# Two attention rounds on eight cores: sparse tests placed earlier, and the order of two matmul pairs

**Trace summary.** One profiled execution on the slowest core, in us unless ns is written; L12 is line 12 of the kernel. 1 busy time (PEld: TensorE's weight loads), 2 busy tenths in 40 slices (PEclk: granted clock), 3 DMA queues, 4 the chain that ended last, 5 costly groups with the idle time before them and its releaser, 6 DMA issues. The chain is left out here.

```text
span 238.3 us, 4850 instructions; the slowest of 8 cores (234.2 to 238.3 us)
## 1 busy us (share of the span) xinstructions
PE 221.5 (93%) x1790; PEld 132.6 (56%) x1790; DVE 182.4 (77%) x398; ACT 146.8 (62%) x334; POOL 67.8 (28%) x206
## 2 busy tenths in 40 slices
PE   7899999999998899899989999999999998489995
PEld 2437666567754468532544545545556456367764
DVE  5489687677745369577999999999998999516766
ACT  2413675566666626365999999999999671230312
POOL 4200005100000030301536566565665720101240
PEclk9999999999999999999999999999999999758999
DMA  6930000000000000000000000000000000000000
GB/s 94 251 108 0 3 3 1 3 0 4 0 3 0 3 0 0 0 3 0 3 0 4 0 3 0 3 0 4 1 3 1 0 3 0 0 0 0 3 0 23
DMA packets 1655, 3.14 MB, mean 13 GB/s; under 512 B 352, under 2 KB 1248, under 8 KB 1632
## 3 DMA queue, kind: packets, MB, share of 16 engines
q1 hardware_dynamic: 1632, 2.83, 5.0%
HBM read 2.70 MB, written 0.13 MB: 12 GB/s over the span
## 5 line engine op out<-in xcount | busy, mean ns | idle before, releaser
L952 DVE TENSOR_REDUCE mpad<-sbank 128x2 f32<-128x1024 f32 x64 | 77.3, 1219 | 17.1 <-PE sbank L563 16.7
L794 ACT ACTIVATE pT<-low 128x512 f32<-128x512 f32 x122 | 67.0, 603 | 31.2 <-PE low L592 29.8
L592 PE MATMUL low<-qp,kx 32*128 32x256 f32 x488 | 79.0, 400 | 0.0
L563 PE MATMUL sbank<-kx,qm 32*128 32x512 f32 x256 | 72.3, 634 | 0.0
L592 PEld LDWEIGHTS low<-qp,kx 32*128 32x128 f32 x488 | 52.8, 184 | 6.6 <-ACT pT L794 2.4
L846 ACT ACTIVATE junk<-E,cand 128x512 bf16<-128x512 f32 x62 | 44.8, 738 | 0.2
L522 PE MATMUL sbank<-warm 128*128 128x512 bf16 x151 | 41.8, 392 | 2.4 <-POOL warm L411 1.4
L626 PE MATMUL pv<-pT,vp 128*32 128x256 f32 x512 | 34.1, 385 | 1.1 <-DVE ctxt L929 0.9
L563 PEld LDWEIGHTS sbank<-kx,qm 32*128 32x128 f32 x256 | 21.0, 183 | 21.0 <-issue 18.0
L522 PEld LDWEIGHTS sbank<-warm 128*128 128x128 bf16 x151 | 12.9, 100 | 23.1 <-issue 11.9
L626 PEld LDWEIGHTS pv<-pT,vp 128*32 128x32 f32 x512 | 13.5, 109 | 17.3 <-issue 9.4
(11 more groups left out here) (209 smaller groups left out, 272.6 us busy)
## 6 DMA issues: line engine op xcount, KB each, us to landing
w_B<-in_B SPq DMA_DIRECT2D x1, 896.0 KB, 11.1
row_pack<-in_rows SPq DMA_DIRECT2D x1, 704.0 KB, 8.8
w_A<-in_A SPq DMA_DIRECT2D x1, 576.0 KB, 9.7
x<-in_x SPq DMA_DIRECT2D x2, 128.0 KB, 3.5
w_first<-in_first SPq DMA_DIRECT2D x1, 206.0 KB, 5.8
out<-x_out SPq DMA_DIRECT2D x2, 64.0 KB, 1.6
colp<-in_colp SPq DMA_DIRECT2D x1, 0.5 KB, 10.9
own_at<-in_own_at SPq DMA_DIRECT2D x1, 1.0 KB, 9.9
```

Source lines behind the costliest of these rows:

```text
L563: last = pe.matmul(sbank[n % 2][:, c, :], qm[g][lines, tokens], kx[K_OF[g]][lines, :], start=True, stop=True)
L592: last = pe.matmul(st_bank(r, item)[:, kt % 2 * HALF:(kt % 2 + 1) * HALF], kx[K_OF[g]][lines, kt * P:(kt + 1) * P], qp[u % 2][lines, :], s ...
L794: act.activation(pT[u % 2][:, j, 2 * a:2 * a + 2, :], st_bank(r, n).rearrange("p (k q) -> p k q", q=HALF), ACT.Exp, scale=SCALE).then_inc( ...
L952: dve.tensor_reduce(lines[:, p % 2 * 2:p % 2 * 2 + 2, ONES_AT[g]], sbank[step % 2][:, :, :], AX.X, ALU.max, negate=True).then_inc(sem("max ...
```

**Timings so far.**

| | before |
|---|---|
| device time, median of 3 | 240.84 us (240.3 to 241.13) |
| the profiled execution | 240.05 us, span of its slowest core 238.3 us |
| TensorE matmul busy | 221.5 us, 93% |
| VectorE busy | 182.4 us, 77% |
| ScalarE busy | 146.8 us, 62% |
| GpSimd busy | 67.8 us, 28% |
| VectorE row maxima (L952), 64 | 77.3 us, mean 1219 ns |
| ScalarE exponentials (L794), 122 records | 67.0 us, mean 603 ns |
| ScalarE tests (L846), 62 | 44.8 us, mean 738 ns |
| VectorE best-of-eight (L978), 24, and replacement (L976), 24 | 15.3 and 16.0 us |

**Computes.**

```python
x = x + attn_a(layernorm(x))      # circulant Q, K, V, 16 heads, softmax(Q K^T * 8**-0.5) V   ("first round")
x = x + ffn(layernorm(x))         # routed: the best half of the tokens
x = x + attn_b(layernorm(x))      # "second round": dense attention and a sparse one
x = x + ffn(layernorm(x))
# the sparse part of attn_b
QK = einsum('bqr,bkr->bqk', Q, K) / sqrt(64)
aw = softmax(QK, axis=-1)
topv, topi = top_k(aw, int(s * 0.2))          # 102 of 512 for each query
sparse_attn = zeros_like(aw).at[..., topi].set(topv)
sparse_attn = sparse_attn / (sum(sparse_attn) + 1e-9)
sparse_output = sparse_attn @ V
fused = sig * dense_output + (1 - sig) * sparse_output
```

**Change tried.** In the second round the tests n = 0 and 1 of both tiles move to step 1, ahead of the piece `sparse_scores` 0, whose part on ScalarE is the exponentials of the other two tiles. The other tests keep their steps. The first best-of-eight piece goes from step 4 to step 2; the 26 pieces are spread over steps 2 to 35 instead of 4 to 35. In the first round TensorE issues the transposed pair of a step before the score pair; in the second round that order stays.

```diff
-FIRST_TOP, LAST_TOP = 4, 37
+FIRST_TOP, LAST_TOP = 2, 37
 FIRST_TEST, LAST_TEST = 1, 35
+FRONT_TESTS = 2
...
         def sparse_sides():
 
-            out = {1: [("sparse_scores", 0)], VALUES_IN: [("project_v", "B"), ("sparse_v", "B")], BIAS_IN: [("bias", "B")]}
+            out = {VALUES_IN: [("project_v", "B"), ("sparse_v", "B")], BIAS_IN: [("bias", "B")]}
+            for n in range(FRONT_TESTS):
+                for b in BITS:
+                    out.setdefault(FIRST_TEST, []).extend([("test", (n, b)), ("level", (n, b))])
+            out[FIRST_TEST].append(("sparse_scores", 0))
             for n in range(TOP_PIECES):
                 step = FIRST_TOP + n * (LAST_TOP - FIRST_TOP) // TOP_PIECES
                 out.setdefault(step, []).append(("top", n))
-            for n in range(TESTS):
+            for n in range(FRONT_TESTS, TESTS):
                 for b in BITS:
                     step = FIRST_TEST + (2 * n + b) * (LAST_TEST - FIRST_TEST) // (2 * TESTS)
                     out.setdefault(step, []).append(("test", (n, b)))
...
             def core(r, step):
+                if r == 0:
+                    for n in transposed(r, step):
+                        st_pair(r, n)
                 if step < PAIRS:
                     s_pair(r, step)
                 elif r and step > PAIRS + 1:
                     pe.wait_ge(sem("max_done"), 2 * PAIRS)
                     keep_warm(wide[3], WARM["end"])
-                for n in transposed(r, step):
-                    st_pair(r, n)
+                if r:
+                    for n in transposed(r, step):
+                        st_pair(r, n)
                 if step in TURN_AT:
                     turns(r, TURN_AT[step])
```

**After the run.** Change in run time: +1.2%.

With the change the kernel takes 243.09 us (median of 4, 240.59 to 243.54) where before takes 240.57 us (median of 4; the table above has the first three): a ratio of 1.0121, 95% interval 1.0079 to 1.0163. It is slower. Ratios here leave out executions in which one die (four of the eight cores) lay over 1% behind the other at a lower clock, and cores or executions called comparable are those without the lower clock over 100 us and more that whole dies show in some executions. For the kernel with the change the ratio rests on two of its four executions, 243.46 and 243.54 us; the other two took 240.59 and 242.73 us. Over all four the mean is 242.58 us, 2.0 us or 0.8% above before's 240.59. So 1.2% may be too much, and two executions that lie 0.1 us apart make its interval look surer than it is.

A forecast was written before the change was run, and what follows sets the result against it. The prediction took VectorE and ScalarE as nearly full in the second round (9.80 and 9.64 of 10 us). First round -0.4 us plus second round +0.2 us gave -0.2 us, rounded to 240.6 us, range 238.9 to 242.0.

The forecast's parts named there:

- the side that had been given 0.28: Whole kernel: the outcome slower, chance 0.28, against faster 0.35 and same 0.37.
- TensorE's share in the delay of the second round's opening: Second round's opening: TensorE's value projections and first transposed pair move about 2 us later with VectorE's addition.
- The delay itself: Second round's opening: two best-of-eight pieces (1.27 and about 1.4 us) ahead of VectorE's addition make it about 2 us later.
- The first round: Transposed pair issued before the score pair finishes 0.05 to 0.1 us sooner in each of 6 or 7 units, -0.4 us.
- Four threshold tests in ScalarE's gap of 3.67 us: Second round's opening: four tests of 0.77 us, about 3.1 us, fit ScalarE's idle 3.67 us, but bring no gain.
- The later start of ScalarE: Second round: first exponential at about 120.4, ScalarE 1.6 us later, most of it absorbed; +0.2 us for the round.
- The slack read from a stretch in mid-round: Second round: ScalarE, busy 9.64 of 10 us, can absorb most of its 1.6 us delay in 3 to 4% slack.
- The counter-case named in the prediction: First round's held score pair starves VectorE's maxima and ScalarE's later start isn't absorbed: about 242 us; slower had chance 0.28.

**Why the prediction was wrong.**

The forecast was 240.6 us (238.9 to 242.0), no change most likely; measured were 243.09, outside the range, on the side that had been given 0.28. The step that failed is TensorE's share in the delay of the second round's opening: its waits there were moved along with everything else and put at no cost. Without that cost the sum is off by 0.9 us: -0.2 us was forecast, and 0.7 us were lost on cores that kept their clock.

**The main cause, which the prediction didn't have.** The early best-of-eight pieces keep VectorE from the maxima and the addition to the queries, TensorE waits twice for them (0.78 and 0.85 us), and behind these waits its granted clock falls to half on some cores: 4 of 8 in the profiled execution, each of which then loses 1.3 to 1.6 us in the round's opening against a core that kept its clock. The time is that of the slowest of eight cores, so it is enough that a few are hit. With seven matmuls on zeros in the two waits and nothing else altered, the same change cost 0.29% (0.12 to 0.47%) instead of 1.21% (0.79 to 1.63%): by these ratios about 2.2 us of the 2.9 are the clock's. The 1.21% rest on two executions; the averages of all comparable ones (four with the waits open, 2.0 us above before; twelve with them filled, 0.7 us above before in the same run) give 1.3 of 2.0 us. Either way it is most of the loss. What makes the time long is the core that is hit twice: of the traced cores those that lost the clock here and again at about 184 us took 241.2 to 241.7 us, those that lost it here alone 238.4 to 239.9, no more than some that kept it here, and the one execution of the whole change without a core at a mean clock as low as theirs (0.972) took 240.59 us. The delay itself was forecast well (1.9 us at the addition, forecast about 2); that TensorE stands idle during it, in a kernel that carries matmuls on zeros to keep it running, was left out of the sum. The Trainium skill, "TensorE: Matmul & The Clock Gate", section "What's actually happening", says that the gate has two levels, 1.2 and 2.4 GHz, set by how busy the array has been, and that the activity window runs freely. The rows agree with the two levels (1.00 and 0.50); the free running would explain why the same gaps hit 4 of 8 cores and spared 4, but no run here shows the window itself.

**The first round: -0.4 us forecast, 0.0 measured.** The transposed pair ahead of the score pair was to end sooner by 0.05 to 0.1 us in each unit. With that alone the kernel took 1.0005 times the time before (0.9984 to 1.0025) and the round's exponentials 57.00 us against 56.92. The round's first exponential did begin 0.08 us sooner, but the round ended no sooner. ScalarE's waits for the transposed products, which the earlier issue was to shorten, came to 27.8 us against 27.4; those of VectorE's maxima changed from 13 of up to 1.5 us to 19 of up to 0.9 us, 12.9 us in sum against 13.2. No row of the trace stood behind the 0.05 to 0.1 us for each unit.

**Four threshold tests in ScalarE's gap of 3.67 us: right.** They fit it (0.73 us were left), and the 3 us were not a gain. Moved alone they gave a ratio of 1.0001 (0.9972 to 1.003): ScalarE then waits 2.61 us for the first transposed product.

**The later start of ScalarE: right in kind, too small in size.** Forecast were +1.6 us at the first exponential, most of it absorbed, +0.2 us in all. On a core that kept its clock the first exponential came 1.36 us later (20.26 against 18.90 us after the round's start) and 0.7 us were left at the end of the round (102.88 against 102.15), which is also what remains when the waits are filled (0.29% of 240 us). The end shows who sets it: the first instruction of VectorE that needs the threshold (`least_kept`), and ScalarE's last test before it. Before, core 4:

```profile
184.94 0.21 ACT L846 ACTIVATION_READ_ACCUMULATOR junk<-E,cand 128x1 f32 x1
...
187.07 0.74 DVE L1008 SCALAR_TENSOR_TENSOR W<-E,floor 128x512 f32<-128x512 f32 x1
```

With the change, core 2:

```profile
185.57 0.21 ACT L855 ACTIVATION_READ_ACCUMULATOR junk<-E,cand 128x1 f32 x1
...
185.66 0.68 DVE L985 MATCH_REPLACE8 W<-top,W 128x512 f32<-128x512 f32 x1
187.08 0.75 DVE L1017 SCALAR_TENSOR_TENSOR W<-E,floor 128x512 f32<-128x512 f32 x1 [0.74 <-POOL floor L464]
```

In before VectorE came to it without a wait. Now it has finished best-of-eight early and waits 0.74 us for the threshold. ScalarE ends the last test for it 86.35 us after the round's start against 85.22: of its 1.36 us 1.13 are still there. The slack read from a stretch in mid-round (ScalarE 96% busy) absorbed only 0.2 us of the delay; what softened it is that before the change this threshold was ready 0.7 us ahead of VectorE (written at 186.41). A likely reason is that exponentials and tests are placed at steps, so that ScalarE cannot run ahead; no run tested that.

**The counter-case named in the prediction** was VectorE starved in the first round by the held score pair, and a late start of ScalarE that isn't absorbed, about 242 us together. The late start was true. The starving was not: VectorE's waits there came to 12.9 us against 13.2. The engine that was starved was TensorE, in the second round.

**What stays open.** Two cores of the profiled execution with the change lost the clock a second time at about 184 us, for about 3 us more, and that made them its slowest. TensorE is busy for all 8 us before it, on a core that was spared too. The same late fall was seen with the tests moved alone (2 of 8 cores, ratio still 1.0001), with the whole change and filled waits (2 of 22 comparable cores) and with best-of-eight alone and filled waits (1 of 8), and not in before or with the first round's order alone (0 of 12). It came on 3 of the 7 cores that had lost the clock in the opening and on 5 of the 61 others. Whether the fall in the opening makes it likelier, and why, was not settled; by itself it did not lengthen the kernel (spans of 238.5 to 239.6 us).

**What to carry to other kernels.**

Before giving a busy engine work earlier than it needs it, look at who waits on its next result: two pieces of 1.3 and 1.4 us put ahead of a serial hand-off (maxima, turn, addition, projections) delay every engine behind it, and work taken from one that would only wait brings nothing. On a kernel whose clock is held up by matmuls on zeros, each new wait of TensorE needs its own filling, or must be priced at the low clock on the unluckiest core. Compare cores at full clock first to get the price of the schedule, and only then the slowest cores.

**What the runs showed of the hardware.**

Two gaps of TensorE of 0.74 to 0.79 and 0.85 us, 2.8 us apart, were followed by a fall of the granted clock from 1.00 to 0.50 on 7 of 18 cores with the same gaps (8 of them in the profiled execution of the whole change, 4 of those hit); with the gaps filled it was none of 30. The low level then lasted about 3 to 4 us although matmuls were running again. The time lost in the opening on such a core was 1.3 to 1.6 us; the loss of the whole kernel, whose time is that of the slowest of eight cores, was between 1.3 and 2.2 us of 240.
